# Issuing the output stores from ScalarE's queue instead of SyncE's

## What was changed

The function `store` leaves SyncE's program, where it was the last thing of a step behind all k moves and the load of the film rows. The same function is put into ScalarE's program, and its call stands at the end of a step behind the last high half of the keys (`k_hi(3)`), before the `end` extra of the step. The waits, the tiles and the semaphores that the stores raise are the same. The last unit's stores, which had a call of their own, are now issued by ScalarE in step 32.

```diff
@@ SyncE
-            def store(v, side, L, b):
-                for t in range(NT):
-                    n = count(sp, 4 * v + t + 1)
-                    sp.wait_ge(s_rows, 16 * 4)
-                    sp.wait_ge(dve_o, n)
-                    sp.dma_start(x_to[L][b][:, t, :], xr[side][:, t, :]).then_inc(s_store[t], 16)
...
                 load_film_rows(u, *A)
-                if Bu:
-                    store(v, 1 - side, *Bu)
...
             for t in range(NT):
                 h_move(31, t)
-            store(31, 1, 1, 15)
@@ ScalarE
+            def store(v, side, L, b):
+                for t in range(NT):
+                    n = count(act, 4 * v + t + 1)
+                    act.wait_ge(s_rows, 16 * 4)
+                    act.wait_ge(dve_o, n)
+                    act.dma_start(x_to[L][b][:, t, :], xr[side][:, t, :]).then_inc(s_store[t], 16)
...
                     v_hi(3)
                     q_hi(3)
                     k_hi(3)
+                store(v, 1 - side, *Bu)
                 also("end")
```

## The computation

```python
xn = layernorm(x)
q, k, v = xn @ Wq + bq, xn @ Wk + bk, xn @ Wv + bv      # k and v masked
q = softmax(q, axis=features_of_a_head)
k = softmax(k, axis=tokens)
attn = einsum('bhse,bhsd->bhed', k, v)
y = einsum('bhtd,bhed->bhte', q, attn)
scale, shift = split(silu(emb) @ film_W + film_b)
h = layernorm(y) * (1 + scale) + shift
out = x + silu(h) @ W_out + b_out
```

## Baseline

| what | value |
|---|---|
| median of 3 runs (range) | 1717.63 us (1713.29 to 1720.05) |
| time of the profiled execution | 1717.0 us |
| its span | 1715.3 us |
| TensorE busy | 1587.9 us (93%) |
| VectorE busy | 1376.2 us (80%) |
| GpSimd busy | 1067.9 us (62%) |
| ScalarE busy | 805.5 us (47%) |
| GpSimd residual (xr) idle before, 128 times | 191.8 us in all |
| output tiles of one layer-1 step, written by VectorE from | 1037.92, 1040.51, 1043.10, 1045.69 us |
| landing of one store, layer 1 (min/median/max) | 4.2/4.5/5.8 us |
| landing of the k moves in that step | 3.2 us |
| landing of two k moves from 425.7 to 429.6 us, beside a ScalarE weight load of 1,024 KB issued at 426.06 us | 5.4 and 7.1 us |
| start of the attention product in that layer-1 step | 1048.1 us |

### One profiled run, no edit

The page is one execution under the profiler, slowest core; times in us unless marked ns, Lnnn a source line. Parts: engine busy times, 40 slices in busy tenths (PEclk is TensorE's granted clock), DMA queues, the critical chain, the costliest instruction groups (busy, mean ns, idle before and its releaser), DMA issues.

```text
span 1715.3 us, 28971 instructions
## 1 busy us (share of the span) xinstructions
PE 1587.9 (93%) x9441; PEld 800.3 (47%) x9441; DVE 1376.2 (80%) x2549; ACT 805.5 (47%) x1382; POOL 1067.9 (62%) x1090
## 2 busy tenths in 40 slices
PE   6669999999999999999999999999999999999995
PEld 2234445544454444454444455444444554444453
DVE  5768886878878778988889877878888888888874
ACT  2534554435444355455555544444554544445541
POOL 2446765655556656667766766766676666666752
PEclk9879999999999999999999999999999999999997
DMA  7526676756766566666676666766656666666543
GB/s 221 144 67 142 145 162 164 171 124 145 181 144 150 122 129 141 142 147 143 142 163 131 140 146 155 151 148 145 146 136 142 147 152 153 147 136 164 106 94 103
DMA packets 598609, 245.67 MB, mean 143 GB/s; under 512 B 544775, under 2 KB 552983, under 8 KB 598509
## 3 DMA queue, kind: packets, MB, share of 16 engines
q1 hardware_dynamic: 590652, 232.89, 60.3%
q10 hardware_dynamic: 7856, 11.54, 2.1%
HBM read 76.44 MB, written 33.69 MB: 64 GB/s over the span
## 4 chain that ended last, share of the span: by engine, by line
PE 62%; DVE 16%; issue 8%; POOL 5%; DMA 5%; SPq 2%; ACT 1%; DVEq 0%; POOLq 0%; ACTq 0%
PE ps L1336 51%; PE ps L1381 4%; PE ps L1398 4%; DVE yh L966 3%; DVE Vs L1022 2%; DVE yh L1018 2%; DVE khl L1026 2%; DVE qf L991 1%; DMA xT<-xh 1%; POOL xh L392 1%; DVE rq L1001 1%; POOL xr L392 1%; DMA x_mid<-xr 1%; POOL qf L392 1%; PE ps L1308 1%
## 5 line engine op out<-in xcount | busy, mean ns | idle before, releaser
L1336 PE MATMUL ps<-wsp,xT 128*128 128x512 f16 x3072 | 683.3, 380 | 40.0 <-DVE Vs L1022 40.0
L1336 PEld LDWEIGHTS ps<-wsp,xT 128*128 128x128 f16 x3072 | 295.5, 98 | 402.6 <-DVE Vs L1022 61.0
L1336 PE MATMUL ps<-xT,wsp 128*128 128x512 f16 x1536 | 357.3, 383 | 0.6 <-DVE wsp L853 0.6
L1336 PE MATMUL ps<-wsp,hT 128*128 128x512 f16 x1536 | 339.5, 381 | 11.2 <-DMA hT<-hhl 11.2
L392 POOL TENSOR_TENSOR xr<-xin,bo 128x512 f32<-128x512 f32 x128 | 174.6, 1394 | 191.8 <-DMA x_mid<-xr 83.7
L595 ACT ACTIVATE kf<-kf,nkmax 128x512 f32<-128x512 f32 x128 | 91.9, 718 | 346.0 <-DVE nkmax L942 345.6
L1336 PEld LDWEIGHTS ps<-wsp,hT 128*128 128x128 f16 x1536 | 151.0, 98 | 194.4 <-DMA hT<-hhl 11.4
L392 POOL TENSOR_TENSOR qhl<-qf,qhl 128x512 f16<-128x512 f32 x128 | 167.3, 1307 | 105.0 <-ACT qhl L640 105.0
L1336 PEld LDWEIGHTS ps<-xT,wsp 128*128 128x128 f16 x1536 | 147.8, 99 | 164.0 <-issue 7.3
L392 POOL TENSOR_TENSOR xh<-xh 128x512 f16<-128x512 f32 x128 | 155.8, 1217 | 97.7 <-ACT xh L587 97.7
L392 POOL TENSOR_TENSOR hhl<-yh,hhl 128x512 f16<-128x512 f32 x128 | 154.2, 1207 | 72.4 <-ACT hhl L616 72.4
(11 more groups left out here) (133 smaller groups left out, 2006.8 us busy)
## 6 DMA issues: line engine op xcount, KB each, us to landing
xin<-in_x SPq DMA_DIRECT2D x16, 1024.0 KB, 5.4
gb<-film_rows SPq DMA_DIRECT2D x32, 512.0 KB, 4.6
x_mid<-xr SPq DMA_DIRECT2D x64, 256.0 KB, 5.0
xin<-x_mid SPq DMA_DIRECT2D x16, 1024.0 KB, 5.5
out<-xr SPq DMA_DIRECT2D x64, 256.0 KB, 4.5
madd<-in_mask_BxS_ik SPq DMA_DIRECT2D x16, 256.0 KB, 3.5
wsp<-in_L_cond_W_emb ACTq DMA_DIRECT2D x4, 1024.0 KB, 6.2
madd<-in_mask_BxSx_fk SPq DMA_DIRECT2D x16, 256.0 KB, 3.5
```

The costliest lines, as they stand in the source:

```text
L1336: last = mm(ps[:, into, :], stationary(a, k), moving(b, k), start=(n == 0), stop=(n == 11))
```

## Expected

TensorE, busy 93% of the span, was taken as the bound. Gains of 9 to 15 us over 31 steps and a few us in early steps, less 4 us, made about 9 us less: 1709 us, range 1690 to 1732.

## Measured

New time over old: 1.0032, so close to no change.

The changed kernel took 1721.45 us (median of 20 runs, 1716.82 to 1725.89) against 1716.12 us for the kernel before, timed with it (20 runs, 1710.16 to 1720.75): ratio 1.0032, 95% interval 1.0022 to 1.0041. It is slower, by about 5.3 us.

A forecast was written before the change was run, and what follows sets the result against it.

The forecast's parts named there:

- the late split: Steps with a weight split at the end start it some 4 us later; with slowed k moves, 4 us taken back.
- slowed k moves: Some k moves are slowed by the change; together with the late split, 4 us taken back from the gain.
- Earlier residuals give 0.3 to 0.5 us a step: GpSimd's residuals mostly end before the low half of As is made: 9 to 15 us gained over 31 steps.
- the strongest way to the other side: Early stores compete with the last q and k moves: 1.1 us in each of 31 steps, ending at about 1740 us.
- Early steps give a few us: Early steps, whose stores were late, gain a few us on top of the gain per step.

The follow-up runs named there:

- thin stores from ScalarE: The changed kernel, but each layer-1 store writes only 16 of its tile's 512 columns, same waits and semaphores: 1705.97 us, ratio 0.9943 to the kernel before.

## Review

### Why the prediction was wrong

**The outcome and its main cause.** 1709 us was forecast, with 1690 to 1732 us as the range; it became 1721.45 us, 0.32% slower than before. The gain that was forecast came, but the same change slowed the k moves by as much, so that a step of layer 1 took 48.53 us (mean of ten) before and after. The main cause of the net loss on top of that is the order of ScalarE's work at the end of step 16, where ScalarE now waits 4.61 us for the last output tile and only then begins the split of a weight. The step after it took 54.82 us instead of 49.76 us. With nothing but two weight splits put ahead of the stores, the kernel came back to 1714.42 us, a ratio of 0.9994 (0.9982 to 1.0007) to the kernel before, and that step to 50.08 us. It takes both costs, though: with the split as late but the stores of layer 1 cut to 16 columns, the ratio was 0.9943.

The forecast did name the late split, by some 4 us; the 4.61 us bear it out. But it was priced, together with the slowed k moves, at 4 us, and by the run it is some 6.5 us alone. GpSimd does the other half of the split ahead of its residuals and everything behind them, so the delay ran through GpSimd into a wait of 3.48 us on TensorE. Behind that wait TensorE's granted clock was 0.50 instead of 1.00 for 3.4 us, and 48 products took 12.46 us instead of 10.52 us. The forecast had nothing for the clock.

**Earlier residuals give 0.3 to 0.5 us a step: right in size, but from a row that was misread.** GpSimd's residuals were forecast from about 1046.3 to 1052.7 us; they ran from 1043.21 to 1051.08 us. From 500 to 1480 us the product that reads As waited 1.9 us in all instead of 13.1 us. With stores of 16 columns, which leave the k moves alone, a layer-1 step took 47.99 us when ScalarE issued them early and 48.50 us when SyncE issued them late: 0.5 us. The forecast took this size from two rows of the kernel before: an As of 1.75 us beside running residuals and one of 0.69 us in the next step, taken to be without them. But residuals ran in that next step too, and there the VectorE instruction just ahead of As took 1.19 us instead of 0.17 us. Of the nine As from 1010 to 1480 us in the kernel before, only two took over 1.4 us. What the runs show is that, beside running residuals, As or what stands ahead of it on VectorE is long, so that the product that reads As started 2.99 us after attention on the mean, and 2.49 us with the residuals early. That the size came out right is in part luck. The Trainium skill says why such a pair collides ("SBUF — State Buffer", section "SBUF: two separate sides"): VectorE and GpSimd share one pair of ports under an exclusive lock, and whoever comes second waits for the whole instruction. The trace agrees, and on both sides: with the residuals mostly over before it, As took 0.69 us, and the residuals of layer 1 took at most 1.28 us, where single ones had taken up to 1.79 us while they ran beside it.

**The step that failed: slowed k moves as a small item of the sum.** This was seen as the strongest way to the other side, at 1.1 us a step, taken from four waits beside ScalarE's weight loads, but in the sum it had only a part of 4 us. It is not an alternative to the gain; it comes with it, in 15 of 19 steps from 500 to 1480 us. From 500 to 1480 us the k moves landed after 3.2 us (median) before and 3.5 us after. TensorE's waits for Ks went from 1.0 to 11.7 us in that stretch. In layer 1 the bytes of the stores cost 48.53 - 47.99 = 0.54 us a step, half of the 1.1 us feared and as much as the whole gain. Over 31 steps that is some 17 us, an estimate from layer 1, where the sum took back 4 us for the k moves and the splits together. Steps 21 to 31 therefore ran at 48.53 us before and after. The right sum was the gain of 0.5 us a step less the same again, less the split. The slack was there to be read in a step of the kernel before: the last k move was issued at 1043.81 us and landed 3.2 us later, at 1047.0 us, with attention at 1048.1 us, so a delay of about 1 us was free and all beyond it counted. The Trainium skill has the rule behind this ("DMA: Bandwidth & Descriptors", sections "Issuing engines are not separate DMA queues" and "Queues, rings and completion order"): transfers of all issuing engines run on the same 16 DMA engines and interleave, and each engine serves its queues in turn. By it a second queue gives the stores a share at once, at the expense of the moves ahead of which they now stand. The traces agree: stores landed after 3.5 us (median, layer 1) from ScalarE's queue against 4.5 us from SyncE's, and k moves were later.

**Early steps give a few us: right.** From attention 2 to 4, where ScalarE's film loads now go behind the stores, the changed kernel took 98.22 us instead of 103.04 us; but a run that differed from the kernel before only in layer 1, by stores of 16 columns, took 100.81 us there, so up to half of the difference may be the spread between executions.

**What stays open.** From attention 18 to 21 the changed kernel lost 3.5 us more. The profile shows where: one wait of 2.93 us for Ks, and behind it 3.4 us at a granted clock of 0.50, in which the attention product took 4.48 us instead of 2.84 us. With the splits first this stretch took 147.04 us, near the 146.19 us of the kernel before. Whether that one long wait follows from the late split or is chance can't be told from one profile each.

### What to carry to other kernels

When a transfer is moved to an idle engine's queue, count what else stands behind it in that engine's order: one piece of work that another engine passes on (here 5 us of a weight split) can cost more than the move gives. A wait can also cost more than its length: behind 3.48 us of idle time TensorE ran 3.4 us at half its clock here. A second queue takes an order away: transfers that waited behind the urgent ones now run beside them, so look at the slack of the urgent ones (here about 1 us) before counting the earlier landing as gain. A cost that is caused by the same event as the gain belongs in the sum, not among the rivals; storing a few columns with all waits kept separates the two.

### What the runs showed of the hardware

The disturbance is also in the issue, not only in the landing. From 1010 to 1480 us seven k moves of the changed kernel took SyncE over 1.4 us to issue, against one in the kernel before and none with thin stores from ScalarE; the median is 1.24 to 1.25 us in all three. The longest, 2.30 us, stands beside the stores at 1092.13 us, behind a q move of 2.11 us, and it landed 6.1 us after its issue:

```profile
1088.42 1.23 SPq L239 DMA_TRANSPOSE Ks<-khl  x1
1089.85 2.11 SPq L249 DMA_TRANSPOSE qT<-qhl  x1
1092.13 2.30 SPq L239 DMA_TRANSPOSE Ks<-khl  x1
...
1088.92 5.33 ACTq L584 DMA_DIRECT2D out<-xr  x4
...
1098.43 4.48 PE L1379 MATMUL ps<-Vs,Ks 128*128 128x128 f16 x48 [2.93 <-DMA Ks<-khl]
```

All four stores stand in one row of ScalarE's queue here because the profile joins them; TensorE's wait of 2.93 us is the longest for Ks from 500 to 1480 us. A store of 256 KB landed after 3.5 us and one of 8 KB after 2.3 us (medians, layer 1, ScalarE's queue), so a thirty-second of the bytes saves only a third of the time to landing, and yet takes the whole disturbance of the k moves away: from 1010 to 1480 us none landed later than 3.6 us after its issue, and TensorE did not wait for Ks.
